# Attention rows built by whole-part transposes and plain transfers, one store of seven PSUM banks, and another order of attentions

**Profiler page.** How to read it: one execution, slowest core, us unless ns; L and a number is a source line. 1 busy time by engine, 2 the same in 40 slices (tenths; PEclk the granted TensorE clock), 3 DMA queues, 4 the chain that set the end, 5 groups by cost and what they waited for, 6 DMA issues and landing times.

```text
span 1105.7 us, 19260 instructions
## 1 busy us (share of the span) xinstructions
PE 994.8 (90%) x6724; PEld 510.6 (46%) x6834; DVE 780.2 (71%) x1792; ACT 776.0 (70%) x1101; POOL 350.2 (32%) x690
## 2 busy tenths in 40 slices
PE   3499879879999999999999999999999999999896
PEld 3233424434455545454455545554454354465354
DVE  3487896888778776977778776877768756656331
ACT  2356678648875788768886787767887967857652
POOL 6400223432253304351152313451224203334221
PEclk9689999989999999999999999999999999899999
DMA  3660045305070515106060425206051050060000
GB/s 102 116 113 1 10 72 98 70 12 104 6 119 1 97 29 94 32 10 116 1 125 1 87 39 81 45 11 115 1 102 14 13 102 11 5 121 2 1 9 12
DMA packets 215374, 58.09 MB, mean 53 GB/s; under 512 B 203882, under 2 KB 215279, under 8 KB 215279
## 3 DMA queue, kind: packets, MB, share of 16 engines
q1 hardware_dynamic: 215278, 56.85, 28.2%
HBM read 4.40 MB, written 2.10 MB: 6 GB/s over the span
## 4 chain that ended last, share of the span: by engine, by line
PE 60%; ACT 13%; issue 12%; DVE 8%; POOL 3%; POOLq 2%; DVEq 1%; another core or an unknown queue 0%; SPq 0%; DMA 0%; ACTq 0%
PE pv L1204 13%; PE wide L1250 11%; PE wide L1183 10%; PE small L1156 9%; ACT probs L836 7%; PE wide L1264 5%; DVE neg_max L981 5%; PE small L1085 4%; PE small L1159 2%; PE wide L1129 2%; PE small L1170 1%; PE small L1225 1%; ACT q_t L827 1%; DVE y L929 1%; PE small L1140 1%
## 5 line engine op out<-in xcount | busy, mean ns | idle before, releaser
L981 DVE TENSOR_REDUCE neg_max<-small 128x1 f32<-128x512 f32 (+3 forms) x1024 | 550.2, 585 | 161.2 <-PE small L1159 89.8
L836 ACT ACTIVATE probs<-wide 128x1024 f32<-128x1024 f32 (+3 forms) x512 | 413.7, 867 | 81.0 <-PE wide L1183 78.4
L1156 PE MATMUL small<-k_t,q_t 128*128 128x512 bf16 (+3 forms) x946 | 294.5, 345 | 25.5 <-DVE neg_max L981 19.3
L1183 PE MATMUL wide<-q_t,k_t 128*128 128x512 bf16 (+3 forms) x992 | 253.2, 342 | 24.4 <-ACT probs L836 15.2
L1204 PE MATMUL pv<-probs,v_one 128*32 128x512 f32 (+3 forms) x2048 | 206.6, 521 | 8.8 <-ACT probs L836 4.8
L1156 PEld LDWEIGHTS small<-k_t,q_t 128*128 128x128 bf16 x1024 | 98.4, 98 | 199.7 <-DVE neg_max L981 78.4
L711 POOL TENSOR_SCALAR_AFFINE_SELECT probs<-probs 128x256 f32<-128x256 f32 x256 | 104.2, 416 | 157.5 <-ACT probs L836 155.0
L1183 PEld LDWEIGHTS wide<-q_t,k_t 128*128 128x128 bf16 x1024 | 78.5, 98 | 114.3 <-ACT probs L836 55.3
L702 POOL CAST q_tok<-neg_max 128x16 bf16<-128x16 f32 x64 | 20.0, 313 | 308.1 <-DVE neg_max L981 307.6
L1159 PE MATMUL small<-mask_qk,id_b 128*128 128x128 bf16 x512 | 108.3, 220 | 1.5 <-issue 0.2
L1204 PEld LDWEIGHTS pv<-probs,v_one 128*32 128x32 f32 x2048 | 55.3, 109 | 109.3 <-issue 87.9
(11 more groups left out here) (135 smaller groups left out, 1056.9 us busy)
## 6 DMA issues: line engine op xcount, KB each, us to landing
x<-in_L_attn_z_dram SPq DMA_DIRECT2D x8, 256.0 KB, 2.9
k_t<-k_tok SPq DMA_TRANSPOSE x128, 3.4
out_dram<-x SPq DMA_DIRECT2D x8, 256.0 KB, 2.3
q_t<-q_tok SPq DMA_TRANSPOSE x64, 3.4
room<-in_L_ffn_e_l_dram SPq DMA_DIRECT2D x2, 256.0 KB, 3.3
room<-in_L_ffn_e_up_dram SPq DMA_DIRECT2D x2, 128.0 KB, 2.4
room<-in_L_ffn_e_w_dram SPq DMA_DIRECT2D x2, 128.0 KB, 2.3
room<-in_L_ffn_e_l_dram SPq DMA_DIRECT2D x2, 128.0 KB, 2.8
```

The source lines that it names most:

```text
L836: nc.scalar.activation(probs[:, step % RING, 2 * half:2 * half + 2, c0:], bank[:, :, c0:], ACT.Exp).then_inc(free, 1)
L981: ins = nc.vector.tensor_reduce(neg_max[:, SET[s, layer], qb, h:h + 1], bank[:, 0:width], AX.X, ALU.max, negate=True)
L1156: ins = nc.tensor.matmul(bank[:, 0:width], q_t[SET[s, layer]][:, h // 2, P * qb:P * (qb + 1)], k_t[SET[s, layer]][:, h % 2, h // 2, 0:widt ...
L1183: ins = nc.tensor.matmul(bank[:, k, c0:], k_t[SET[s, layer]][:, k, pair, P * kb:P * (kb + 1)], q_t[SET[s, layer]][:, pair, c0:], start=Tru ...
```

**Starting point.**

- median of 3 runs: 1105.82 us (1105.76 to 1106.32)
- profiled execution, its own time: 1107.46 us
- its span: 1105.7 us
- PE busy: 994.8 us (90%)
- DVE busy: 780.2 us (71%)
- ACT busy: 776.0 us (70%)
- POOL busy: 350.2 us (32%)
- chain that ended last: PE 60%, ACT 13%, issue 12%, DVE 8%, POOL 3%
- DMA: 58.09 MB in 215374 packets, 28.2% of 16 engines' span on the main queue

**Task.**

```python
def _L0_attn_ref(z, ...):                       # layer 0
    zn = (z - mu) / jnp.sqrt(var + EPS) * ln_scale + ln_bias
    qkv5 = (zn @ w_qkv).reshape(b, n, H, HD, 3)
    scores = jnp.einsum('bhqd,bhkd->bhqk', q, k) / SCALING
    att = jax.nn.softmax(scores, axis=-1)
    out = jnp.einsum('bhal,bhlv->bhav', att, v)
    return z + (out @ w_proj + b_proj)
...
def _L0_ffn_ref(x, ...):                        # layer 1
    h = _rms(x, n1_w)
    q = _rms(heads(wq), qn_w); k = _rms(heads(wk), kn_w); v = heads(wv)
    scores = jnp.where(causal, jnp.einsum('bhqd,bhkd->bhqk', q, k) * HD ** (-0.5), -jnp.inf)
    ao = (softmax(scores) @ v) @ wo.T ; ao[:, :, :32] = 0
    x = x + ao
    xf = _rms(x, n2_w)                          # router, top 2 of 4, renormed
    o0 = _gelu(xf @ e0_up.T) @ e0_down.T
    o1 = jax.nn.silu(xf @ e1_w1.T) * (xf @ e1_w2.T) @ e1_down.T
    o2 = _gelu(_gelu(_gelu(xf @ e2_l1.T) @ e2_l2.T) @ e2_l3.T) @ e2_l4.T
    o3 = _gelu(_gelu(xf @ e3_down.T) @ e3_up.T) @ e3_out.T
    return x + moe                              # moe[:, :, :32] = 0
x = x + _L0_attn_ref(_layernorm(x), ...)
x = x + _L0_ffn_ref(_layernorm(x), ...)
```

**Modification.** The three bf16 parts of q and k stay in token layout, with channels ordered so that one head parity fills one half of the partitions (the projection reads its weights in that order). TensorE turns each part whole (three tasks of eight transposes), ScalarE and VectorE copy the result to `turned`, and plain DMAs place 8-partition pieces of it into the row slots of `q_t` and `k_t`: 26 transfers for a preparation. The maxima are turned alone (four transposes of 8 columns instead of eight of 128), copied to `m_t` and placed by four more DMAs a group. The two pairs and the three small banks become one store of seven (`room`), where a wide task takes a pair and the masked shifted scores of the last two key blocks take one bank. "Values" is a task for each step and no longer for two. The order of attentions becomes (0,0), (1,0), (2,0), (0,1), (3,0), (1,1), ..., (7,0), (5,1), (6,1), (7,1). The ranks (`FIRST`), `SWITCH`, `FEED` and the assumed costs are other numbers, so each engine's order changes throughout. Four x1 buffers instead of three.

```diff
-SMALL = 3
-X1 = 3
+BANKS = 7
+OPEN = 2
+THIRD = 1
+X1 = 4
 AHEAD = 0.8
-FEED = {"dve": 200.0, "act": 100.0}
-ATTENTIONS = [(0, 0)]
-for _s in range(1, SEQS):
-    ATTENTIONS += [(_s, 0), (_s - 1, 1)]
-ATTENTIONS += [(SEQS - 1, 1)]
+FEED = {"dve": 300.0, "act": 200.0}
+ATTENTIONS = [(0, 0), (1, 0)]
+for _s in range(2, SEQS):
+    ATTENTIONS += [(_s, 0), (_s - 2, 1)]
+ATTENTIONS += [(SEQS - 2, 1), (SEQS - 1, 1)]
...
+            do("pool", ("part3", s, layer), 2.5, ("act", ("part2", s, layer)), prior("pe", "turn_r"))
+        for i, (name, engine, cost) in enumerate((("turn_k", "act", 1.03), ("turn_q", "dve", 1.15), ("turn_r", "act", 1.03))):
+            task = (name, s, layer)
+            do("pe", task, 0.5, ("pool", ("part3", s, layer)) if i == 2 else ("act", ("part2", s, layer)), prior("sp", "rows", i), take="small")
+            do(engine, task, cost, ("pe", task), give=task)
+            do("sp", ("rows", s, layer, i), 3.0, (engine, task), same_set("pe", "shifted", STEPS - 1, 1),
+               ("sp", ("rows", s, layer, i - 1)) if i else None)
...
+    @staticmethod
+    def room(take, banks, now):
+        free = [t <= now for t in banks]
+        pairs = [b for b in (0, 2) if free[b] and free[b + 1]]
+        if take == "wide":
+            return (pairs[0], pairs[0] + 1) if pairs else (4, 5) if THIRD and free[4] and free[5] else ()
+        singles = [b for b in (6, 5, 4) if free[b]] + [b for b in range(4) if free[b] and not free[b ^ 1]]
+        return (singles[0],) if singles else (pairs[-1],) if len(pairs) >= OPEN else ()
...
-SWITCH = 0.0
+SWITCH = 3.0
...
+        def shifted_in(bank, layer, kb):
+            width = TOKENS - P * kb if layer else TOKENS
+            if layer and kb >= 2:
+                return bank[:, 0:2 * width].rearrange("p (k n) -> p k n", k=2)
+            return bank[:, :, TOKENS - width:]
...
@@ SyncE @@
+                        for slot in slots:
+                            for b in range(2):
+                                to = ROWS * b + HD * slot
+                                sp.dma_start(rows(slice(to, to + HD), b), turned[ROWS * b:ROWS * (b + 1), which, parts[slot], :]).then_inc(landed[at], 16)
...
-                        for k in range(BLOCKS):
-                            sp.dma_start_transpose(out=q_t[SET[s, layer]][:, :, P * k:P * (k + 1)],
-                                                   in_=q_tok[SET[s, layer]][:, k, :, :].rearrange("p h r -> p (h r)")).then_inc(qt_landed[SET[s, layer]], 16)
...
+                elif name == "max_rows":
+                    freed(sp, ("max_rows", s, layer, g))
+                    for j in range(GROUP):
+                        to = ROWS * (j % 2) + MAX_ROW
+                        sp.dma_start(q_t[at][to:to + 2, 2 * g + j // 2, :], m_t[at][2 * j:2 * j + 2, g % 2, :]).then_inc(max_landed[at][g % 2], 16)
...
@@ GpSimd @@
-                    nc.gpsimd.tensor_tensor(k_rows[:, :, 5, :], r, p2, ALU.subtract)
-                    nc.gpsimd.tensor_copy(k_rows[:, :, 0:5:2, :], p1.unsqueeze(2).broadcast_to([P, G, 3, HD]))
-                    nc.gpsimd.tensor_copy(k_rows[:, :, 1:4:2, :], p2.unsqueeze(2).broadcast_to([P, G, 2, HD])).then_inc(ktok_ready[a][layer], 1)
+                    nc.gpsimd.tensor_tensor(part3[:, :, :, :], rest[:, :, :, :], part2[:, :, :, :], ALU.subtract).then_inc(part3_ready[layer], 1)
...
@@ ScalarE @@
-                    nc.scalar.activation(q_rows[:, :, 0:2, :], p1.unsqueeze(2).broadcast_to([P, G, 2, HD]), ACT.Copy)
-                    nc.scalar.activation(q_rows[:, :, 5, :], p1, ACT.Copy)
-                    nc.scalar.activation(q_rows[:, :, 2:4, :], p2.unsqueeze(2).broadcast_to([P, G, 2, HD]), ACT.Copy).then_inc(qtok_ready[layer], 1)
+                    nc.scalar.activation(to, made, ACT.Copy).then_inc(free, 1)
...
-                    nc.scalar.activation(flat(q_t[SET[s, layer]][:, 2 * g:2 * g + 2, :]), bank[:, :].bitcast(BF16), ACT.Copy).then_inc(free, 1)
+                    nc.scalar.activation(m_t[SET[s, layer]][:, g % 2, :], bank[0:2 * GROUP, :].bitcast(BF16)[:, 0:TOKENS], ACT.Copy).then_inc(free, 1)
...
@@ TensorE @@
-                        ins = nc.tensor.matmul(dst[:, 2 * D * k:2 * D * (k + 1)], n_t[layer][:, P * k:P * (k + 1)], flat(w_in),
+                        ins = nc.tensor.matmul(dst[:, 2 * D * k:2 * D * (k + 1)], n_t[layer][:, P * k:P * (k + 1)],
+                                               w_in.rearrange("p a (h c) -> p a c h", h=PAIRS),
...
+                    for a in range(2):
+                        for k in range(BLOCKS):
+                            ins = nc.tensor.transpose(dst[:, TOKENS * a + P * k:TOKENS * a + P * (k + 1)],
+                                                      two[a][:, k, :], id_b[:, :])
...
-                    for a in range(2):
-                        for k in range(BLOCKS):
-                            h = GROUP * g + 2 * a
-                            ins = nc.tensor.transpose(dst[:, TOKENS * a + P * k:TOKENS * a + P * (k + 1)],
-                                                      q_tok[SET[s, layer]][:, k, h:h + 2, :].rearrange("p h r -> p (h r)"), id_b[:, :])
+                    for k in range(BLOCKS):
+                        ins = nc.tensor.transpose(dst[0:2 * GROUP, P * k:P * (k + 1)],
+                                                  m_tok[SET[s, layer]][:, g, k, :, :].rearrange("p h r -> p (h r)"), id_b[:, :])
```

More of the change, by code:

```diff
@@ L215, in attention @@
             task, (_, qb) = ("score", s, layer, tile), head_block(tile)
-            first = {0: ("sp", ("rows", s, layer, 1)), 2 * BLOCKS: ("sp", ("rows", s, layer, 2))}.get(tile)
+            first = [] if tile else [("sp", ("rows", s, layer, 2))] + (
+                [] if last_in_set((s, layer)) else [("pool", ("clear_k", SET[s, layer])), ("dve", ("clear_q", SET[s, layer]))])
             before = ("score", s, layer, tile - 1)
-            do("pe", task, SCORE["pe"][layer][qb], first, ("pe", before) if tile else None, take="small")
+            do("pe", task, SCORE["pe"][layer][qb], *first, ("pe", before) if tile else None, take="small")
             do("dve", task, SCORE["dve"][layer][qb], ("pe", task),
@@ L224, in attention @@
                ("pool", ("max_rows", s, layer, g - 1)) if g else None)
-            do("pe", task, 0.45, ("pool", task), take="small")
-            do("act", task, 1.0, ("pe", task), give=task)
+            do("pe", task, 0.25, ("pool", task), ("sp", ("max_rows", s, layer, g - 2)) if g >= 2 else
+               ("sp", ("max_rows", *last_in_set((s, layer)), g + 2)) if last_in_set((s, layer)) else None, take="small")
+            do("act", task, 0.6, ("pe", task), give=task)
+            do("sp", task, 0.5, ("act", task))
             task = ("group_out", s, layer, g)
@@ L236, in attention @@
                 before = before_in(SHIFTED, task)
-                do("pe", task, SHIFT["pe"][layer][kb], ("act", ("max_rows", s, layer, g)) if kb + half == 0 else None,
-                   ("pe", before) if before else None, take="wide")
+                do("pe", task, SHIFT["pe"][layer][kb], ("sp", ("max_rows", s, layer, g)) if kb + half == 0 else None,
+                   ("pe", before) if before else None, take="small" if layer and kb >= 2 else "wide")
                 do("act", task, SHIFT["act"][layer][kb], ("pe", task), ("act", before) if before else None,
@@ L242, in attention @@
                     do("pool", task, 0.45, ("act", task))
[L243 to L248, removed]
+            task, made = ("values", s, layer, i), "pool" if layer else "act"
+            do("pe", task, VALUES[layer][kb], (made, ("shifted", s, layer, i, 0)), (made, ("shifted", s, layer, i, 1)),
+               ("act", ("v", s, layer)) if i == 0 else None,
+               None if step == 0 else ("act" if kb == 0 else "pe", STEP_TASK[step - 1]))
             if kb == BLOCKS - 1:
@@ L297, in run @@
                     _, _, take, _, kind = self.parts[key]
-                    if time > now or take and min(banks[take]) > now:
+                    if time > now or take and not self.room(take, banks, now):
                         continue
@@ L317, in run @@
                 if take:
[L318 to L321, removed]
+                    mine = self.room(take, banks, now)
+                    self.fills[key[1]] = mine, used[mine[0]], list(dict.fromkeys(last[b] for b in mine if last[b]))
+                    used[mine[0]] += 1
+                    for b in mine:
+                        banks[b], last[b] = float("inf"), key[1]
                 if give:
-                    banks[self.fills[give][0]][self.fills[give][1]] = now + cost + LAG[name]
+                    for b in self.fills[give][0]:
+                        banks[b] = now + cost + LAG[name]
                 for f in follow[key]:
@@ L331, in run @@
                 times = [t for t in free.values() if t > now] + [t for r in ready.values() for t in r.values() if t > now]
```

(89 more changed lines are left out.)

192 lines of the change are left out of this document (84 added, 108 removed).

**Outcome.** Run time went up by 18.5%.

The changed kernel takes 1311.4 us (median of 4 runs, 1307.7 to 1312.3) against 1105.9 us before: a ratio of 1.185 with a 95% interval of 1.183 to 1.188. It is 18.5% slower; faster was forecast.

The account below looks back on a forecast made before the run. TensorE was taken to bound the kernel: 1106 us plus 8 for its added work minus 28 for closed gaps gave 1086 us, 8 in 10 between 1055 and 1120, with faster at 0.70.

Parts of the forecast that it names:

- TensorE sets the end, with at most 5 us a round to gain.: Middle of the run: TensorE busy 115 of 120 us; at most some 5 us a round, 40 in all, from its gaps.
- The gaps that were to close by 28 us: TensorE's idle gaps, 40 us in all, waits for the two score rings largest after the start: 28 us expected to close.
- Twenty-six transfers at some 0.4 us take about as long as the transposes.: Start of the kernel: 26 plain transfers at some 0.4 us of issue take about as long as GpSimd's transposes at 1.33 each.
- TensorE's own work grows by 8 to 10 us.: TensorE: turns of the maxima minus 20, of the parts plus 30; plus 10 us busy, plus 8 with overlaps taken off.
- At the start nothing is won.: First score, at 47.1 us, gains nothing; three first attentions without expert work may cost a few us, given back at the end.
- The second attention two rounds behind and the seven banks give TensorE more to choose from.: Throughout the rounds: more choice of work for TensorE, so 28 of the 40 us of gaps close.
- ScalarE and GpSimd get lighter.: ScalarE's copies minus 37 us together, GpSimd some 60 less; neither bounds, but both free TensorE earlier.
- The strongest other side: Maxima's transfers on SyncE's queue stall shifted scores 1 to 2 us in half of 64 groups, gaps stay: about 1130; slower 0.24.

**Why the prediction was wrong.**

The main cause: the 26 plain transfers with which each preparation builds q_t and k_t stand between the last shifted scores of one attention and the first score of the attention two places later. In the case read from the trace they take 24.7 us there, where the kernel before had its first rows after some 15 us, and TensorE, whose order is fixed ahead, ran out of other work. With 18 of the 26 left out, and every compute engine's order kept, the time fell from 1311 to 1151 us; before the change it was 1106.

**"TensorE sets the end, with at most 5 us a round to gain."** Right for the kernel before (115.07 of 120 us busy in its middle, and some of the missing 5 are matmuls that its trace lacks, 823 for 835 weight loads, so the gaps to be won were even smaller). It didn't stay so: in the changed kernel TensorE's time without work rose from 110.9 to 241.5 us. The gaps that were to close by 28 us opened by 131.

**"Twenty-six transfers at some 0.4 us take about as long as the transposes."** This is the step that failed, twice. The size: they took 0.61 us each, not 0.4, and 4.8 us passed from the end of the last issue to the first score; counted from the first issue, one case in the middle lasted from 589.1 to 613.8 us, where the eight transposes that the first score needed and their landing take 11.8 + 3.35 us. The place: the sum put this at the start of the kernel alone. But a row buffer is free only when the attention two places earlier has made its last shifted scores, so this path comes back before every attention but the first two. With eight transfers instead of 26 TensorE was busy 118.11 of 120 us in the middle; with all 26 kept and their bytes cut to a quarter the time was 1254 us and the issue of each still 0.61 us. So of some 160 us, 57 hang on bytes and pieces and about 100 on the number issued one after the other by one engine. The Trainium skill, "DMA: Bandwidth & Descriptors", "Rules for kernel authors", says of many small transfers to coalesce them into a large one, since under 64 KB most of what is paid is overhead. These moved 64 KB each, and the trace agrees: the number was worth more here (about 100 us) than three quarters of the bytes (57).

**What the plan assumed.** The code showed it: 3.0 us for each of three stages of transfers and 2.5 us of landing, 11.5 us in all. The kernel before had 6.0 us for each stage of four transposes, which took 5.4 to 6.4, so its order fitted. An order fixed ahead is only as good as its costs: TensorE reached first scores and stood up to 12.5 us. But giving the plan the measured costs alone moved the time only from 1311 to 1304 us. With them TensorE stood behind a wait that the plan didn't have: ScalarE's copy of the next turned part waited for all twelve k transfers where the plan counted ten, 62.2 us in nine waits, up to 15.8 us. With that wait split as well it was 3.4 us once, and the time was 1245 us. The split alone, with the old costs, was not run. The prediction looked at neither.

**"TensorE's own work grows by 8 to 10 us."** It grew by some 75 us by the groups. The turns were near: plus 16 (55.7 for 39.9) against plus 10. Missed were the projection, whose weights are read with a stride of 64 bytes (383 to 418 ns became 611 to 617, plus 26 us; read in plain order 415 ns again, and 15 us off the time), and the values, which gained 33 us of busy time when made a step at a time instead of two. A values matmul itself is hardly longer (521 ns before, 526 with eight transfers, where the group still has 232 us of busy time for 207), so what grew is mostly the time that they don't share with each other; no run took the values apart. The lower granted clock (0.93 on average, 0.975 before) made a score matmul 355 ns where it was 345, and the busy time of the two score groups grew by 5 us in all.

**"At the start nothing is won."** Worse: the first score moved from 47.1 to 68.3 us. From the first row transfer to the first score it is 22.1 us for 13.1, so 9 of the 21 us are the path again. The other 12 were lost by the end of the first transposed norm's VectorE step, at 33.5 us for 21.6. GpSimd clears k_t in four passes of 3.5 us for each buffer; the norm's first GpSimd step began 3 us later than before, and VectorE's two norm steps, which ran while GpSimd cleared, took 3.91 and 7.38 us for 1.11 each. That the clears slowed them is read from the times side by side; no run isolated it.

**"The second attention two rounds behind and the seven banks give TensorE more to choose from."** The order of attentions put back, with costs and waits mended, took 1247 us against 1245: no effect that these runs show. The banks weren't tested alone. What can be said is that with few transfers, new order and new banks TensorE was busy 118.11 us of 120, so they did no visible harm in the middle.

**"ScalarE and GpSimd get lighter."** So it was, by less than the 37 and 60 us forecast (ScalarE 776.0 to 763.3 us, GpSimd 350.2 to 316.2), and nothing shows a gain from it: TensorE's wait for ScalarE's exp went only from 15.2 to 12.0 us, while it now waited for transfers.

**The strongest other side named the wrong transfers.** It let the maxima's four transfers a group stall the shifted scores, 1130 us. TensorE waited 4.4 us on them in all; the large ones in the same queue cost 79.4 us of its named waits (54.3 and 25.1), and ScalarE's copies waited for them another 26.5 us.

The kernel with mended costs and waits is still 140 us slower than the one before. With eight transfers, and neither mended, only 45 us were left (1151 for 1106), so some 95 of the 140 go with the number and size of the transfers, if nothing else binds first. In the other 45 lie the strided weights (15 us measured), the 12 us at the start and the values; how these add up is open.

**What to carry to other kernels.**

Ask where in the steady round a new path of transfers begins and ends (here: buffer free to first use), count its issues times the issue time of one on its queue plus the last landing, and compare that with what it replaces; a cheaper transfer at the start can be a dearer path in each round. Where a program fixes its orders by assumed costs, take the costs and the waits of new tasks from a trace, both of them: the costs alone gave 7 us, both together 66. When a copy's source is re-laid to please a transfer, look at who else reads with the new stride.

**What the runs showed of the hardware.**

- A plain transfer inside SBUF cost SyncE's queue 0.61 us to issue with 64 KB in 64 pieces, 0.61 us with 16 KB in 16, and 0.56 us with 2 KB in two: nearly independent of size. A transposing one cost 1.34 us. These are medians.
- A float32 matmul that streams 256 columns took 612 ns with 64 bytes between columns and 379 ns with adjoining ones (medians). The Trainium skill, "SBUF — State Buffer", "Door 1: The DMA port swizzle", says that reads which go to a new 16-byte line at each access pay a penalty, so that float32 can be strided freely only within four elements. By that rule the trace agrees; a smaller stride was not run.
- The same layout change made VectorE's reduction of 1024 float32 over 8 channels take 2015 ns where it had taken 1212 (a step of 32 bytes between the summed elements in place of adjoining ones).
- A GpSimd clear of 32 or 64 partitions by 4096 bf16 took 3.50 us, and one of all 128 partitions in the kernel before 3.51: splitting it by partitions gave four passes of the same length.
- A VectorE norm step (`tensor_scalar`, 128x128 float32) took 3.45 to 3.69 us in the stretch in which GpSimd cleared k_t, and 0.34 us in the kernel before with no clear beside it.
